# Order of the first units on three engines: rotary swaps, the mask's bound and one rotation

### What does this kernel compute?

```python
q, k, v = layernorm(x) @ wq, ctx @ wk, ctx @ wv
q, k = rope(q), rope(k)          # x * cos + swapped halves of x * sin
w = softmax(where(mask, q @ k.T / sqrt(128), -1e9))
x = x + tanh(g_xattn) * ((w @ v) @ wo)
h = silu(layernorm(x) @ W_gate.T) * (layernorm(x) @ W_up.T)
x = x + tanh(g_ffn) * (h @ W_down.T)
```

### What does the change do?

Four places of the written-out order, and none of the work itself. On ACT, the swap of unit (0, 0, 1) goes ahead of rows 4 and 5 of the layer norm, and the gate's tanh and the mask's bound go behind rows 6 and 7 and their transposed copies. The swap of (1, 0, 0) goes ahead of the exponentials of unit 2, and that of (1, 0, 2) into the first slot of the loop. DVE rotates (1, 0, 0) ahead of the inverted sums of unit 2, and (1, 0, 2) in the first slot. POOL subtracts the high part of query weight 2 ahead of the sum of (0, 1, 0), and has (1, 0, 2) in the first slot. TensorE's order and the DMA queue's stay as they are.

```diff
--- before.py
+++ after.py
@@ -915,15 +915,11 @@
             first_xn(2)
             first_xn(3)
             swap_halves((0, 1, 0))
-            first_row(4)
-            first_row(5)
             split_w(("q", 0, 2))
             split_w(("q", 0, 3))
             swap_halves((0, 0, 1))
-            act.wait_ge(gates_in, 16)
-            act.activation(gate_tanh[:, :], gate_in[:, :], ACT.Tanh).then_inc(tanh_ok, 1)
-            act.wait_ge(bound_cmp, 1)
-            act.activation(bound[:, :, :], bound[:, :, :], ACT.Copy, scale=-NO_BOUND, bias=-MASKED).then_inc(bound_ok, 1)
+            first_row(4)
+            first_row(5)
             swap_halves((0, 0, 2))
             first_xn(4)
             first_xn(5)
@@ -932,6 +928,10 @@
             swap_halves((0, 0, 3))
             first_xn(6)
             first_xn(7)
+            act.wait_ge(gates_in, 16)
+            act.activation(gate_tanh[:, :], gate_in[:, :], ACT.Tanh).then_inc(tanh_ok, 1)
+            act.wait_ge(bound_cmp, 1)
+            act.activation(bound[:, :, :], bound[:, :, :], ACT.Copy, scale=-NO_BOUND, bias=-MASKED).then_inc(bound_ok, 1)
             split_w(("o", 0, 0))
             split_w(("o", 0, 1))
             swap_halves((0, 0, 4))
@@ -949,21 +949,22 @@
             swap_halves((0, 1, 4))
             normalise(1)
             split_w(("q", 1, 2))
+            swap_halves((1, 0, 0))
             exponentials(2)
             split_w(("q", 1, 3))
-            swap_halves((1, 0, 0))
             exponentials(3)
             normalise(2)
             take_probs(0)
             swap_halves((1, 0, 1))
             normalise(3)
-            swap_halves((1, 0, 2))
 
             for u in range(UNITS):
                 g, b = slot_of(u)
                 take_outputs(u)
                 if g < G - 1 or b == 0:
                     take_probs(u + 1)
+                if u == 0:
+                    swap_halves((1, 0, 2))
                 if g < G - 1:
                     for blk in first_weights(u):
                         split_w(blk)
@@ -1255,17 +1256,18 @@
             rotate((0, 1, 4))
             turn_probs(1)
             row_max(3)
+            rotate((1, 0, 0))
             invert_sums(2)
-            rotate((1, 0, 0))
             invert_sums(3)
             turn_probs(2)
             rotate((1, 0, 1))
-            rotate((1, 0, 2))
             row_max(4)
 
             for u in range(UNITS):
                 g, b = slot_of(u)
                 split_outputs(u)
+                if u == 0:
+                    rotate((1, 0, 2))
                 if g == G - 1 and b in (5, 6):
                     weight_sums(0, (b - 4,))
                 if u + AHEAD - 2 < UNITS:
@@ -1465,8 +1467,8 @@
             split_w(("q", 0, 0))
             split_w(("q", 0, 1))
             ln_scale(HALF, B, 2)
+            split_w(("q", 0, 2))
             rotate((0, 1, 0))
-            split_w(("q", 0, 2))
             split_w(("q", 0, 3))
             for h in range(HPG):
                 rotate((0, 0, 1 + h))
```

### What does the profiler show before the change?

How to read it: one execution, slowest core, us unless ns; L and a number is a source line. 1 busy time by engine, 2 the same in 40 slices (tenths; PEclk the granted TensorE clock), 3 DMA queues, 4 the chain that set the end, 5 groups by cost and what they waited for, 6 DMA issues and landing times. The chain is left out here.

```text
span 739.0 us, 11440 instructions
## 1 busy us (share of the span) xinstructions
PE 721.7 (98%) x3622; PEld 610.3 (83%) x3622; DVE 469.9 (64%) x832; ACT 486.4 (66%) x1327; POOL 386.0 (52%) x330
## 2 busy tenths in 40 slices
PE   7999899999999999999999999999998999999998
PEld 7877788888888888888888888888776788888876
DVE  5676766655666665656666555556777876768731
ACT  5789887666677775767787676667877653433331
POOL 3647556445456553455565355444588645345343
PEclk9999999999999999999999999999999999999999
DMA  9313433323233413333333323122554033221231
GB/s 323 131 34 111 146 100 114 97 75 114 91 110 110 133 58 100 100 102 90 126 113 100 104 89 110 55 72 88 163 170 123 21 108 94 77 86 58 71 129 58
DMA packets 69996, 76.85 MB, mean 104 GB/s; under 512 B 7857, under 2 KB 41265, under 8 KB 69937
## 3 DMA queue, kind: packets, MB, share of 16 engines
q1 hardware_dynamic: 69936, 76.12, 32.5%
HBM read 57.21 MB, written 18.87 MB: 103 GB/s over the span
## 5 line engine op out<-in xcount | busy, mean ns | idle before, releaser
L1434 POOL TENSOR_TENSOR q_rot<-rope_c,rope_s 128x512 f32<-128x512 f32 x64 | 83.0, 1296 | 174.6 <-DVE rope_s L1154 174.6
L1149 DVE TENSOR_TENSOR rope_c<-bank,tables 128x512 f32<-128x512 f32 x80 | 55.3, 692 | 155.6 <-ACT swap L853 154.2
L852 ACT ACTIVATE swap<-bank 64x512 f32<-64x512 f32 x80 | 47.7, 596 | 111.3 <-PE bank L470 111.1
L468 PE MATMUL bank<-xn_hi,wq_hi 128*128 128x512 f32 x256 | 102.5, 400 | 2.7 <-DVE rope_c L1149 2.5
L468 PE MATMUL bank<-wo_hi,ot_hi 128*128 128x512 f32 x256 | 100.0, 391 | 1.3 <-issue 1.3
L469 PE MATMUL bank<-xn_lo,wq_hi 128*128 128x512 f32 x256 | 100.0, 391 | 0.0
L470 PE MATMUL bank<-xn_hi,wq_lo 128*128 128x512 f32 x256 | 99.7, 390 | 0.0
L470 PE MATMUL bank<-wo_hi,ot_lo 128*128 128x512 f32 x256 | 99.7, 389 | 0.0
L469 PE MATMUL bank<-wo_lo,ot_hi 128*128 128x512 f32 x256 | 99.6, 389 | 0.0
L866 ACT ACTIVATE prob<-bank,nmax 128x128 f32<-128x128 f32 x256 | 90.3, 371 | 3.9 <-DVE nmax L1173 3.9
L874 ACT ACTIVATE prob<-prob,rinv 128x128 f32<-128x128 f32 x240 | 77.0, 394 | 12.3 <-DVE rinv L1177 12.3
(11 more groups left out here) (199 smaller groups left out, 1801.5 us busy)
## 6 DMA issues: line engine op xcount, KB each, us to landing
p_scratch<-turned SPq DMA_DIRECT2D x64, 256.0 KB, 2.0
pt_raw<-p_scratch SPq DMA_DIRECT2D x256, 64.0 KB, 2.0
raw<-in_w_ffn SPq DMA_DIRECT2D x55, 256.0 KB, 2.7
raw<-in_wq SPq DMA_DIRECT2D x32, 256.0 KB, 2.8
raw<-in_wo SPq DMA_DIRECT2D x32, 256.0 KB, 3.0
q_rot<-in_ctx_t SPq DMA_DIRECT2D x8, 256.0 KB, 5.7
raw<-in_wv SPq DMA_DIRECT2D x8, 256.0 KB, 2.8
raw<-in_wk SPq DMA_DIRECT2D x8, 256.0 KB, 2.8
```

Source lines behind the costliest of these rows:

```text
L468: pe.matmul(out_ps, lh, rh, start=first, stop=False)
L852: act.activation(swap[0:P // 2, n % 2, :], ps[P // 2:P, :], ACT.Copy)
L1149: dve.tensor_tensor(heads(rope_c[:, n % 2, :]), heads(ps_rope[n % 2][:, :]), over_heads(cos_k if unit[2] == 0 else cos_q), ALU.mult).then_ ...
L1434: pool.tensor_tensor(rotated(unit), rope_c[:, n % 2, :], rope_s[:, n % 2, :], ALU.add).then_inc(rot_ok, 1)
```

### What were the times without the change?

| what | before |
|---|---|
| median of 3 runs | 741.42 us (740.56 to 742.38) |
| the profiled execution | 740.91 us, span 739.0 us |
| busy: PE, PEld | 721.7 us (98%), 610.3 us (83%) |
| busy: DVE, ACT, POOL | 469.9 (64%), 486.4 (66%), 386.0 us (52%) |
| mean granted TensorE clock | 0.998 |
| chain that ended last | PE 20%, DVE 1%, others 0% |

### What was expected?

PE was taken to bound the kernel, busy for 98% of the span, with gains only in its few waits. The terms 1.6 + 0 + 1.8 = 3.4 us, less a little, gave 741.42 - 3.2 = 738.2 us, range 736.6 to 740.4.

### Did it help?

The edit saved 0.64% of the run time.

The changed kernel takes 736.94 us (median of 6 runs, 735.82 to 737.46), against 741.77 us for the kernel before (6 runs, 740.56 to 742.38): the ratio is 0.9936, 95% interval 0.9923 to 0.9949. The two profiled executions took 737.46 and 740.91 us, 3.45 us apart, so the medians moved somewhat more than the traces.

A forecast was written before the change was run, and what follows sets the result against it.

The forecast's parts named there:

- The swap inside the wait for the layer norm's shift: On ACT before rows 4 and 5: rope_c comes before PE asks; PE's waits of 1.24 and 0.63 us go, 1.6 us credited.
- The wait of 0.63 us for `xn_lo` goes as well: At PE: with the bound out of the way too, this wait goes with that of 1.24 us, 1.6 us credited together.
- The early swap of (1, 0, 0) nets nothing: Ahead of ACT's exponentials: PE's 1.23 us rope_c wait goes, about 1.3 us for pt_lo opens at the first weigh_values; credited 0.
- The sum of (1, 0, 2) out of the way of unit 1's low part on POOL: With that rotation later, pt_lo of unit 1 is there before PE wants it; the 1.85 us wait goes, 1.8 us credited.
- Less a little: Behind the removed waits PE hardly waits, so the 3.4 us gain carries to the end slightly reduced, to 3.2 us.
- The forecast's way to a slower time: DVE's later rotation of (1, 0, 2) delays unit 3; a later weigh_values waits, about 5 us lost: 743.8 us; slower given 0.05.
- the 3.4 and 3.2 us of the forecast: Over the whole kernel: 3.4 us is the sum of the credited gains, 3.2 us what was taken off 741.42 us.

### Why was the prediction right?

The time came out inside the forecast's range and near its fast end: 736.94 us, where 738.2 us was predicted with a range of 736.6 to 740.4. The main cause: PE, which is busy for 98% of the span, was rid of two stretches of idle time before the regular loop had settled, 3.5 us net by the traces, and the rest of the program, 652 us of it, ran in the same time behind it. Three parts of the change were run one by one. The first, the swap of (0, 0, 1) put into ACT's wait for the layer norm's shift, with the later bound and POOL's earlier query weight 2, gave 2.1 us by the trace: the kernel took 738.56 us with it alone, against 741.31. The third, the swap, rotation and sum of (1, 0, 2) put off into the first slot of the loop, gave 1.4 us net: 738.84 us with it alone. The second, the earlier swap and rotation of (1, 0, 0), gave nothing clear of noise: 740.64 us with it alone, and 737.11 us with the change less this part.

- **The swap inside the wait for the layer norm's shift** (credited with 1.6 us): right, and 2.1 us by the trace. ACT did the swap of (0, 0, 1) at 31.61 instead of 34.31 us, so that `rope_c` was read before PE asked. The projection that had waited 1.24 us started 0.79 us behind the start of the transposes ahead of it, where it had been 2.27 us, so 1.48 us came from there. The other 0.6 us came behind it, nearly all of it at the start of (0, 1, 1), where a listed wait of 0.28 us for `xn_lo` is gone too; the forecast had not named that wait. The bound's new place and POOL's were not run apart from the swap.
- **The wait of 0.63 us for `xn_lo` goes as well**: wrong. It stayed, at 0.65 us, with another cause. It had been ACT that was late; now DVE is, since its `rope_s` took 1.58 us there instead of 0.68. The lines are in the section on the hardware.
- **The early swap of (1, 0, 0) nets nothing**: right, and so was its reason. The wait of 1.23 us for `rope_c` went, and one of 1.13 us for `pt_lo` opened (forecast: 1.3), because ACT reaches `take_probs` of unit 0 no sooner with the same work ahead of it: 17.76 us behind the first scores with this part alone, 17.79 us before. From the first scores to the first `weigh_values` it was 19.81 us with this part alone, before 19.83; with the change less this part, the next products started within 0.07 us of those of the whole change.
- **The sum of (1, 0, 2) out of the way of unit 1's low part on POOL** (credited with 1.8 us): right. The wait of 1.85 us at the second `weigh_values` went, 1.97 us from the first to the second `weigh_values` (4.47 us in place of 6.44).
- **"Less a little" behind it** (0.2 us): too small, it was 0.58 us, at the third `weigh_values`. DVE's rotation now stands ahead of the inverted sums of unit 4. ACT had finished that unit's exponentials by 72.5 us and waited 0.80 us for the sums (0.25 us before), so its normalisation came at 73.31 us, the swap of (1, 0, 3) behind that, POOL's sum of (1, 0, 3) behind that, and the low part of unit 2 behind that sum; the third `weigh_values` waited 0.41 us. The forecast's way to a slower time, a loss of 5 us because the later rotation holds up DVE's turn of unit 3, started from the same rotation; the runs show the sums of unit 4 in its place, and about a tenth of that.

The sum by the trace is 2.15 + 1.97 - 0.58 = 3.5 us, less 0.14 us by which that execution started later: the 3.4 us of the spans, and close to the 3.4 and 3.2 us of the forecast. That closeness is in part luck: the first part was credited 0.55 us too little though one of its two waits stayed, the third 0.17 us too little, and the loss behind them came out 0.38 us larger.

The medians moved by 4.8 us and, in a second measurement of the changed kernel, by 4.3 us (736.45 against 740.78). The interval of the first is 3.8 to 5.7 us, which leaves out the 3.4 us of the traces, that of the second 2.6 to 5.3, which holds them. By the medians about 1 us is not in the waits that the traces show, and the forecast had no term for it. Executions of the kernel before alone range from 738.67 to 742.94 us. The traces show three places of that size in which executions differ: up to the first transposes (18.53 to 21.32 us), at the very end (3.6 to 5.4 us behind the last matmul), and a stretch at half clock behind a wait.

The clock on record speaks for the last. A mean granted clock of 0.998 or lower stands in 32 of the 57 recorded executions of the kernels in which PE idles 1.85 us ahead of the second `weigh_values`, and in none of the 33 in which that wait is gone or filled. Of the 37 of these executions that are of the kernel before, the 23 with the low clock took 741.5 us on the mean, the other 14 739.8 us; 1.6 us in 23 of 37 is 1.0 us on the mean, an estimate of the size that is wanted. It is not shown all the same. With idle products of PE in the wait of 1.85 us, the ratio to the kernel before was 0.9994 (0.9980 to 1.0007). And the profiled execution of the kernel before, itself at 0.998, had its low clock at 10 to 13 us and not behind the wait. So it stays open how much of that 1 us belongs to the change.

### What carries over to other kernels?

Where one engine is busy for almost the whole span, look for its few waits, and for each ask what the engine named there had been doing: a wait of that engine for something unrelated, with the needed work right behind it in program order, is the cheapest time to win. Before crediting a removed wait, follow the next product that the engine needs: if its chain is on another full engine, the wait only moves on by one. Cutting the trace at the same few instructions of the bounding engine in every variant gives most stretches to some hundredths of a microsecond, where the total differs by 2 to 4 us from one execution to the next. It does so only for executions that start alike: the way from the first transposes to the first `weigh_values` took 46.30 to 46.34 us in three kernels with the earlier swap of (0, 0, 1), and 46.96 us in a further execution of the changed kernel that reached those transposes 1.8 us sooner.

### What was not expected of the hardware?

DVE's product of two tiles in SBUF (`rope_s`, from `swap` and the tables) stood while POOL ran. DVE in the changed kernel, the one that POOL's sum at 35.95 us overlaps and one with POOL idle:

```profile
35.61 0.69 DVE L1150 TENSOR_TENSOR rope_c<-bank,tables 128x512 f32<-128x512 f32 x1 [0.76 <-ACT swap L853]
36.22 1.58 DVE L1155 TENSOR_TENSOR rope_s<-swap,tables 128x512 f32<-128x512 f32 x1
37.73 1.27 DVE L1068 TENSOR_TENSOR xn_lo<-bank,xn_hi 128x512 fp32r<-128x512 f32 x2
...
39.95 0.68 DVE L1155 TENSOR_TENSOR rope_s<-swap,tables 128x512 f32<-128x512 f32 x1
```

POOL's sum runs from 35.95 to 37.25 us. `rope_s` started at 36.22 and ended at 37.80, 0.55 us behind POOL's end; alone it takes 0.68 us. `rope_c` at 35.61 us, with one operand in PSUM, kept its 0.69 us though POOL was working throughout it. The Trainium skill, page "SBUF — State Buffer", section "Who interferes with whom", says that a DVE instruction with two SBUF inputs contends with a GpSimd instruction that reads SBUF, and that the order of issue decides which of the two blocks. The trace agrees: 0.90 us longer, and released with POOL's end. The other order stands 2 us ahead of it: POOL's low part of a query weight, from 34.27 us, met a `rope_s` that ran until 34.86 us, and took 1.74 us, where the one at 31.77 us took 1.28.

In the trace of the kernel that has only the earlier swap and rotation of (1, 0, 0), PE's clock fell. Windows of it (width, PE busy and instructions, granted clock, DMA share, GB/s):

```profile
72.00:75.00 3.00, 1.17 (x6) 1.00 0.01 2
75.00:78.00 3.00, 3.00 (x9) 0.51 0.56 198
78.00:81.00 3.00, 3.00 (x18) 0.92 0.26 76
81.00:84.00 3.00, 3.00 (x15) 1.00 0.84 289
```

PE had stood 1.83 us ahead of 74.59 us and 1.13 us ahead of 68.17. From about 75 us its matmuls of 512 columns start 0.43 us apart, which is 1.2 GHz, and later 0.23 us apart, at 2.4 GHz; the way from the second to the third `weigh_values` took 8.76 in place of 7.20 us. A wait of 1.84 or 1.85 us stands at the same place in the traces of the kernel before and of the kernel with only the earlier swap of (0, 0, 1), and there the clock stayed at 1.00 behind it. What tells the executions apart is not shown. Those two have a slow stretch near their start, behind PE's wait for its first weights, and this one has none. In the kernel before the granted clock was 0.50 from 9.9 to 13.1 us, with matmuls of 256 columns 0.21 us apart in place of 0.12. In the other one they were as far apart from 7.8 to 11.5 us, but the rows list a granted clock of 1.00 there.
